# Four graph layers on one core: the last three passes one chunk per step, own products moved to the pass before, slot work and degrees moved forward

**Profile.** How to read it: one execution, slowest core, us unless ns; L and a number is a source line. 1 busy time by engine, 2 the same in 40 slices (tenths; PEclk the granted TensorE clock), 3 DMA queues, 4 the chain that set the end, 5 groups by cost and what they waited for, 6 DMA issues and landing times. The chain is left out here.

```text
span 7886.1 us, 101079 instructions
## 1 busy us (share of the span) xinstructions
PE 5174.8 (66%) x25189; PEld 3631.3 (46%) x25189; DVE 4517.8 (57%) x12620; ACT 2834.5 (36%) x6272; POOL 3790.5 (48%) x3700
## 2 busy tenths in 40 slices
PE   0588845375757767456534444699999766788665
PEld 0466634343435444354333444577777544444333
DVE  3355546487878977666775444566666433333343
ACT  0466633162534525344300222566666311111000
POOL 4565354773553726413657888000000377333577
PEclk9999867697979989778856677899999887888777
DMA  2344355444627364244233333454444466555444
GB/s 69 124 155 137 121 126 166 128 123 143 178 76 243 92 183 143 80 150 150 72 95 113 60 63 56 146 192 189 188 188 187 154 216 217 188 179 177 141 152 128
DMA packets 775304, 1121.37 MB, mean 142 GB/s; under 512 B 116893, under 2 KB 405933, under 8 KB 774991
## 3 DMA queue, kind: packets, MB, share of 16 engines
q1 hardware_dynamic: 386096, 650.79, 25.2%
q0 software_dynamic: 142192, 236.74, 11.8%
q10 hardware_dynamic: 246800, 231.53, 8.6%
HBM read 547.64 MB, written 578.72 MB: 143 GB/s over the span
## 5 line engine op out<-in xcount | busy, mean ns | idle before, releaser
L1353 POOL DMA_INDIRECT source_rows<-hp_table,idxE x980 | 976.8, 997 | 407.4 <-issue 296.2
L2179 POOL COPY sagen_x_kept<-sagen_rx 128x512 f32<-128x512 f32 x98 | 85.8, 914 | 1170.2 <-DVE sagen_fin L2279 1128.2
L2597 ACT ACTIVATE sage_new<-sage_psO,bcol 128x512 f32<-128x512 f32 x245 | 157.7, 684 | 1256.8 <-PE sage_psO L2659 1256.8
L2448 POOL DMA_INDIRECT sage_ring<-hidden_table,idxS x392 | 393.0, 1003 | 432.5 <-DVE sage_gw L2539 287.0
L2658 PE MATMUL sage_psO<-sage_own,Ws 128*128 128x512 f32 x784 | 478.4, 696 | 106.0 <-DVE sage_rows L2560 92.6
L2130 PE MATMUL bysrc_ps<-bysrc_r,bysrc_same 128*128 128x128 f32 x1568 | 293.8, 373 | 356.1 <-ACT bysrc_r L470 351.6
L2549 DVE TENSOR_TENSOR_SCAN sage_agg<-sage_carried,sage_agg,sage_psA 128x512 f32<-128x512 uint8 x245 | 302.6, 1268 | 348.1 <-PE sage_psA L2630 319.2
L2130 PEld LDWEIGHTS bysrc_ps<-bysrc_r,bysrc_same 128*128 128x128 f32 x1568 | 284.7, 285 | 365.4 <-issue 357.9
L2659 PE MATMUL sage_psO<-sage_agg,Wn 128*128 128x512 f32 x784 | 434.5, 638 | 0.0
L2630 PE MATMUL sage_psA<-ident,sage_gw 128*128 128x128 f32 x980 | 173.5, 334 | 296.1 <-DVE sage_gw L2539 296.0
L2539 DVE TENSOR_TENSOR sage_gw<-sage_ring,invdeg 128x1024 f32<-128x1024 f32 (+1 forms) x147 | 151.6, 1044 | 376.0 <-DMA sage_ring<-r_x_table,sage_srcI 215.1
(11 more groups left out here) (404 smaller groups left out, 15119.9 us busy)
## 6 DMA issues: line engine op xcount, KB each, us to landing
hp_table<-chain_hp SPq DMA_DIRECT2D x294, 256.0 KB, 2.4
msg_hd<-hp_table SPq DMA_DIRECT2D x294, 256.0 KB, 2.8
hp_table<-msg_rows ACTq DMA_DIRECT2D x245, 256.0 KB, 4.8
r_x_table<-sagen_rx SPq DMA_DIRECT2D x98, 512.0 KB, 2.6
hidden_table<-sagen_h0row SPq DMA_DIRECT2D x98, 512.0 KB, 2.7
hidden_table<-sagen_h1row SPq DMA_DIRECT2D x98, 512.0 KB, 4.6
h_of_dst_T<-sage_new ACTq DMA_DIRECT2D x196, 256.0 KB, 3.4
hidden_table<-sage_rows ACTq DMA_DIRECT2D x98, 512.0 KB, 4.2
```

The costliest lines, as they stand in the source:

```text
L1353: pool.indirect_dma_start(out=rows[:, m * K4 + k, :], out_offset=None, in_=c.HP[l], in_offset=bass.IndirectOffsetOnAxis(ap=column(c.idxE, ...
L2448: pool.indirect_dma_start(out=ring[b][:, k, :], out_offset=None, in_=table, in_offset=bass.IndirectOffsetOnAxis(ap=column(srcI if s == 0 e ...
```

**Starting point.**

| | us |
|---|---|
| median of 3 runs | 7875.73 (7866.82 to 7880.14) |
| the profiled execution, own time | 7887.85 |
| its span | 7886.1, mean granted clock 0.832 |
| TensorE / VectorE / ScalarE / GpSimd busy | 5174.8 / 4517.8 / 2834.5 / 3790.5 |
| weights stage: VectorE's last instruction | starts at 182.97 |
| first gather of the source chain | starts at 234.5 |
| source chain, last VectorE instruction | starts at 1008.76 |
| degrees, last VectorE instruction | starts at 1037.70 |
| own rows, first load | starts at 1041.3 |
| slot reads | 1306.5 to 1560.7 |
| products of the three SAGE passes | 6247.6 to 7867.4 |

**Computes.**

```python
deg = segment_sum(ones, edge_dst, num_segments=n)
inv_deg = where(deg > 0, 1 / maximum(deg, 1), 0)[:, None]
def sage_conv(h, Ws, Wn, b):
    agg = segment_sum(h[edge_src], edge_dst, num_segments=n)
    return h @ Ws + (agg * inv_deg) @ Wn + b
h = relu(sage_conv(x, Ws0, Wn0, b0))   # 128 -> 256
h = relu(sage_conv(h, Ws1, Wn1, b1))   # 256 -> 256
h = relu(sage_conv(h, Ws2, Wn2, b2))   # 256 -> 128
```

**Modification.**

- `sage_edges`: each engine steps through single chunks instead of pairs, turn-back and row copies are one chunk behind the products, and semaphores count halves of the output. The products of the new rows with the second convolution's Ws (`own_part`) are made in pass 0, stored to DRAM (`h1_own_part_T`) and added by VectorE in pass 1 (`with_part`); pass 0 no longer stores h1 in columns, pass 1 no longer loads it. Pass 1 copies its rows on ScalarE.
- The weights stage gathers 15 destination chunks instead of 22, the source chain the other 34, seven jobs per step, and all 49 slot writes; 27 of the 49 slot reads go to the own-rows stage, 22 stay in the first message pass.
- The degrees go to the end of the weights stage.
- The weight loads go over two queues, the edge features behind them.

```diff
 def prepare_weights(nc, c, w):
...
         def _(sp):
-            sp.wait_ge(S("ea_clear"), 1)
-            ea = w["edge_attr_16"]
-            sp.dma_start(eat[0:qf, :, :], ea[0:qf * 256, :].rearrange("(q j) f -> q j f", j=256)).then_inc(S("ea_in"), 16)
...
-            for dst, src in loads:
+            for dst, src in loads[0::2]:
                 sp.dma_start(dst, src).then_inc(S("w_in"), 16)
+        @block.scalar
+        def _(act):
+            for dst, src in loads[1::2]:
+                act.dma_start(dst, src).then_inc(S("w_in"), 16)
+            act.wait_ge(S("ea_clear"), 1)
+            ea = w["edge_attr_16"]
+            act.dma_start(eat[0:qf, :, :], ea[0:qf * 256, :].rearrange("(q j) f -> q j f", j=256)).then_inc(S("ea_in"), 16)
...
+            jobs.put_rest(pool, c.XD)
+            jobs.all_landed(pool)
...
+            v.wait_ge(S("el"), 5)
+            degrees.vector(v)
...
+            degrees.tensor(pe)
...
-EARLY_DST, EARLY_SLOTS = 22, 14
+EARLY_DST, EARLY_FOUND = 15, 27
...
     def dst_rows(self, pool, table, target, a, b):
...
+            self.waiting.append(m)
+            if len(self.waiting) > deep // 2:
+                self.put(pool, target)
+    def put(self, pool, target):
+        g = self.waiting.pop(0)
+        j = g % self.deep
+        pool.wait_ge(self.S(f"slot{j}"), self.base[j])
+        self.gate(pool)
+        pool.dma_start(edge_rows(target, g), self.ring[j][:]).then_inc(self.S(f"slot{j}"), 16)
+        self.base[j] += 16
...
 def source_chain(nc, c, x):
...
-                ahead = min(d.EM, done + 4)
...
+                ahead = min(d.EM, done + 7)
+                jobs.dst_rows(pool, x, c.XD, done, ahead)
+                if ahead == d.EM:
+                    jobs.put_rest(pool, c.XD)
+                more = min(d.EM, slots + 7 - (ahead - done))
+                jobs.slots_out(pool, slots, more)
+                done, slots = ahead, more
+            jobs.slots_out(pool, slots, d.EM)
...
 def first_own_rows(nc, c):
...
-            jobs.slots_out(pool, EARLY_SLOTS, d.EM)
+            jobs.slots_in(pool, c.found, 0, EARLY_FOUND)
...
 def gat_messages(nc, c, l):
...
-                jobs.slots_in(pool, found)
+                jobs.slots_in(pool, c.found, EARLY_FOUND, d.EM)
...
+def steps(eng, count, body):
+    body(0, 0, False)
+    loops = max((count - 4) // 2, 0)
+    if loops:
+        with eng.Fori(0, loops) as i:
+            body(i * 2 + 1, 1, True)
+            body(i * 2 + 2, 0, True)
+    for g in range(2 * loops + 1, count):
+        body(g, g % 2, True)
...
 def sage_edges(nc, c, s, out):
...
+        @block.sync
...
+                if s == 1:
+                    for o in range(2):
+                        fetch(f"part{o}_", part[o][b][:], chunk(c.PT[o * P:(o + 1) * P, :], g, MAC), "new", (g + 1) * FO, b)
...
+        @block.vector
...
+            def with_part(g, b):
+                for o in range(2):
+                    loaded(v, f"part{o}_", g, b)
+                    v.wait_ge(S("dense"), (g + 2) * FO + o + 1)
+                    v.tensor_tensor(part[o][b][:], psO[o][b][:], part[o][b][:], ALU.add).then_inc(S("whole"), 1)
...
+            def body(g, b, behind):
+                if s == 0 and behind:
+                    row_copies(g - 1, 1 - b)
+                if s == 1:
+                    with_part(g, b)
+                if s == 2 and behind:
+                    result(g - 1, 1 - b)
+                if within(g, 2, EM):
+                    carry(g + 2, b)
+                if within(g, 3, EM):
+                    weigh(g + 3, 1 - b)
...
+        @block.scalar
...
+            def body(g, b, behind):
+                if s == 0:
+                    for o in range(2):
+                        hidden(g, b, o)
+                    if within(g, 2, EM):
+                        own_rows(g + 2, b)
+                    if behind:
+                        rows_stored(g - 1, 1 - b)
+                        own_parts(g - 1, 1 - b)
+                        columns_out(g - 1, 1 - b, "part_kept", "part_out", c.PT, part)
+                if s == 1:
+                    for o in range(2):
+                        if behind:
+                            row_copy(g - 1, 1 - b, o)
+                        hidden(g, b, o)
+                    if behind:
+                        rows_stored(g - 1, 1 - b)
+                    columns_out(g, b, "new", "new_out", c.HT, new)
+                if s == 2:
+                    hidden(g, b, 0)
...
+        @block.tensor
...
+            def own_part(g, b):
+                for o in range(2):
+                    pe.wait_ge(S("rows"), (g + 2) * FO + o + 1)
+                    for f in range(2):
+                        last = pe.matmul(psO[o][b][:], c.Ws[1][:, f, o * P:(o + 1) * P], new[f][b][:], start=(f == 0), stop=(f == 1))
+                    last.then_inc(S("part"), 1)
+            def body(g, b, behind):
+                for o in range(FO):
+                    dense(g, b, o)
+                    if behind:
+                        turned_back(g - 1, 1 - b, o)
+                if within(g, 2, EM):
+                    sums(g + 2, b)
+                if s == 0 and behind:
+                    own_part(g - 1, 1 - b)
...
 def graph_kernel(nc, w, out):
...
         source_chain(nc, c, w["x"])
-        edge_degrees(nc, c)
```

More of the change, by code:

```diff
@@ L253, in prepare_edges, with __init__, start, parts @@
     S.end()
+class Runs:
+    def __init__(self, st, nc, c, S):
+        self.c, self.S = c, S
+        self.low = st.enter_context(nc.sbuf_tensor(f"{S.tag}_low", [4, c.d.QP + 1], F32))
+        self.zero = st.enter_context(nc.sbuf_tensor(f"{S.tag}_zero", [4, c.d.QP + 1], F32))
+        self.back = st.enter_context(nc.sbuf_tensor(f"{S.tag}_back", [4, c.d.QP + 1], F32))
+        self.psE = st.enter_context(nc.psum_tensor(f"{S.tag}_psE", [P, 512], F32))
+        self.psC = st.enter_context(nc.psum_tensor(f"{S.tag}_psC", [P, 512], F32))
+    def start(self, v):
+        S = self.S
+        v.memset(self.low[:], -BIG)
+        v.memset(self.zero[:], 0.0)
+        v.memset(self.back[:], 0.0).then_inc(S("edges_set"), 1)
+        v.wait_ge(S("edges_set"), 1)
+    def parts(self, kind):
+        c, q = self.c, self.c.d.QP
+        if kind == "sum":
+            return c.contF, c.wholeF, c.runF, self.zero, 0.0, ALU.mult, ALU.add
+        if kind == "max":
+            return c.negF, c.negWholeF, c.negRunF, self.low, -BIG, ALU.add, ALU.max
+        return c.contB, c.wholeB, c.runB, self.back, 0.0, ALU.mult, ALU.add
+    def vector(self, v, name, kind, heads, out, vals):
+        S, q = self.S, self.c.d.QP
+        cont, whole, run, ends, init, op0, op1 = self.parts(kind)
+        a = cont[0:q, 0, :]
+        if kind == "spread":
+            for h in range(heads):
+                o, x = out[0:q, h, :], vals[0:q, h, :]
+                last = v.tensor_tensor_scan(o[:, ::-1], a[:, ::-1], x[:, ::-1], init, op0, op1)
+            last.then_inc(S(name + "_y"), 1)
+            v.wait_ge(S(name + "_end"), 1)
+            v.tensor_tensor_scan(ends[0:heads, 0:q][:, ::-1], whole[0:heads, :][:, ::-1], self.psE[0:heads, 0:q][:, ::-1],
+                                 init, op0, op1).then_inc(S(name + "_c"), 1)
+        else:
+            for h in range(heads):
+                last = v.tensor_tensor_scan(out[0:q, h, :], a, vals[0:q, h, :], init, op0, op1)
+            last.then_inc(S(name + "_y"), 1)
+            v.wait_ge(S(name + "_end"), 1)
+            v.tensor_tensor_scan(ends[0:heads, 1:q + 1], whole[0:heads, :], self.psE[0:heads, 0:q],
+                                 init, op0, op1).then_inc(S(name + "_c"), 1)
+        v.wait_ge(S(name + "_carry"), 1)
+        for h in range(heads):
+            last = v.scalar_tensor_tensor(out=out[0:q, h, :], in0=run[0:q, :], scalar=self.psC[0:q, h:h + 1],
+                                          in1=out[0:q, h, :], op0=op0, op1=op1)
+        last.then_inc(S(name), 1)
+        v.wait_ge(S(name), 1)
+    def tensor(self, pe, name, kind, heads, out):
+        S, q, c = self.S, self.c.d.QP, self.c
+        ends = self.parts(kind)[3]
+        pe.wait_ge(S(name + "_y"), 1)
+        edge = 0 if kind == "spread" else 255
+        pe.transpose(self.psE[0:heads, 0:q], out[0:q, 0:heads, edge], c.ident[0:q, 0:q]).then_inc(S(name + "_end"), 1)
+        pe.wait_ge(S(name + "_c"), 1)
+        carried = ends[0:heads, 1:q + 1] if kind == "spread" else ends[0:heads, 0:q]
+        pe.transpose(self.psC[0:q, 0:heads], carried, c.ident[0:heads, 0:heads]).then_inc(S(name + "_carry"), 1)
@@ new lines, with __init__, sb, vector @@
+class Degrees:
+    def __init__(self, st, nc, c, S):
+        def sb(name, h=1):
+            return st.enter_context(nc.sbuf_tensor(f"{S.tag}_{name}", [P, h, 256], F32))
+        self.c, self.S = c, S
+        self.one, self.deg, self.dl, self.deg_all, self.inv = sb("one"), sb("deg"), sb("dl"), sb("deg_all"), sb("inv")
+        self.esum = [sb(f"esum{l}") for l in range(5)]
+        self.runs = Runs(st, nc, c, S)
```

(273 more changed lines are left out.)

199 lines of the change are left out of this document (62 added, 137 removed).

**Outcome.** New time over old: 0.9691, so faster.

The changed kernel took 7631.2 us (7628.53 to 7636.0, four runs) beside 7876.18 us before (7866.82 to 7880.14, four runs): ratio 0.9691, interval 0.9675 to 0.9708, 245 us less. The profiled execution has a span of 7626.6 us against 7886.1, 259.5 us less, at a mean granted clock of 0.85 against 0.832.

A forecast was written before the change was run, and what follows sets the result against it. The prediction took the end to be set by stages running one after another and summed them: -200 + 40 - 30 - 89 - 50 - 29 = -358, hence 7518 us, range 7410 to 7640.

The forecast's parts named there:

- the third pass: Third SAGE pass: it keeps its GpSimd work, eight indirect transfers per chunk, and goes from 546 to 516 us, -30.
- The second pass: Second SAGE pass: without the moved products and with one chunk per step, 400 us expected, -200; transfers alone about 320.
- The first pass: First SAGE pass: takes the products, 474 us of TensorE inside 500, at times bound by TensorE: 540 us, +40.
- The counter-case: First SAGE pass at half the granted clock, near 900 us; second saves only 50; about 8030 us; slower given 0.03.
- Slots: End of the first message pass: reading 27 of 49 chunks earlier removes VectorE's wait for slot reads, -89 us.
- Start: Weights stage: fifteen GpSimd chunks and 21 us of degrees behind the edge scores end it near 185 us, -50.
- Degrees and chain: Degrees block with its barriers goes, -29 us; in the source chain three more gather chunks fit barely, 0.

**Why the prediction was right, and where its sum was not.**

**The main cause.** The change gained 155 to 172 us ahead of the SAGE passes (with these three passes left as before, the kernel took 7726.22 us, 155 less than before) and 279 us in the second of them. What kept it from more is a ring of waits in the third, which went from 544 to 723 us. With nothing altered but the order of GpSimd's queue there (gathers ahead of scatters), the kernel took 7438.9 us (ratio 0.9432 to the kernel before), about 192 us less than the change as it stood.

7631 us lay inside the range, 7410 to 7640, but only because errors in the rebuilt passes partly cancelled: the third came out 209 us longer than forecast (+179 for -30), the second 79 us shorter (-279 for -200) and the first 28 us shorter (+12 for +40). The third pass's error alone would have made 7727 us of the forecast 7518, outside the range. That the time fell inside is luck.

**The step that failed: the third pass.** I wrote that it "keeps its GpSimd work: 546 to 516". The work was kept; GpSimd was busy 405 us before and 387 after. What I did not check was the order in which the two in-order queues ask for one another. After the change VectorE weighs chunk g+3 ahead of the result of chunk g; GpSimd issues the gathers of g+3 behind the scatters of g-1; so result, scatters, gathers, landing and weighing form one chain, 14.66 us per chunk, where GpSimd alone needs 10.3. In pairs the weighing took gathers that had been issued a pair earlier, and the chain stayed open: GpSimd waited 12 us for results in the whole pass, after the change 217. Two runs confirm it: with the gathers ahead of the scatters the pass took 523 us; with the scatters still first, but the weighing two chunks ahead in place of three, 611 us (one run). A count of work per engine cannot show this; the order of the queues can.

A gather's landing counts in such a chain, though its record does not show it: the last gather's record lasts 0.95 us, and the chain of waits has 2.72 us from its start to its landing, with VectorE's weighing 2.85 us behind that start. The Trainium skill (Perfetto Trace Analysis, section "DMA Instruction — SWDGE (GPSIMD)") says that the record of a transfer issued by GpSimd ends when the descriptors are written, not when the data are there; this trace agrees in so far as the landing comes 1.8 us after the record's end.

**The second pass: right in kind, too small.** I expected 600 to 400 us and it went from 603 to 324. I had named the floor, about 320 us of transfers (0.53 of 600), and then kept 80 us above it for waits that did not come: the transfers are now busy 0.94 of 322 us at 329 GB/s. With the products left in place and single-chunk steps alone, the pass took 449 us (one run), with TensorE busy 427 of 445. So the steps (with the row copies moved to ScalarE) gave 154 us and the moved products on top of them 125; I had put the gain on the two together without splitting it. The steps alone did not reach the transfers' bound; whether the moved products would have with pairs was not run.

**The first pass: +12, not +40.** TensorE took over the products (324 to 439 us busy, 150 expected, 115 measured) and the pass stayed with GpSimd: 528 us for 98 groups of four issues, with no gap over 0.3 us between issues from 6060 to 6570, where with the products left in the second pass it took 518. The counter-case, that this denser pass would run near 900 us at half the granted clock, did not come; its granted clock rose from 0.79 to 0.98.

**Slots: right, and a little more.** The wait for the slot reads, 89 us, was forecast to go and went: slot reads to the next pass 267.5 to 173.0 us. The own-rows stage, which I left at 0, also became 15 us shorter; it lost 35 chunks of slot writes and got 27 chunks of reads, but that this is the reason was not tested.

**Start: -44 for -50, about as the sum had it.** The sum let the weights stage, with 15 chunks on GpSimd in place of 22 and the degrees behind the edge scores, end near 185 us. GpSimd's 15 chunks were out of the way by about 130 us, VectorE's last instructions there start at 183.26, and the next stage's first gather at 190.3 in place of 234.5. What the sum did not have is a wait of VectorE for the edge features, 52 us, which now follow the weight loads of their queue: the weights came 73 us earlier (49 for 122), but the edge scores began only 21 us earlier (117.8 us, 138.5 before), and the degrees took these up.

**Degrees and chain: -11 for -29.** The degrees block went, which was worth 25 us (31.8 us between the chain's last VectorE instruction and the own rows before, 6.9 after). But the source chain, where the sum put the added gathers at 0 because they "fit barely", grew from 775 us (234.5 to its last VectorE instruction's end at 1009.5) to 789 (190.3 to 979.3). GpSimd had 202 us of waiting for VectorE in the chain and now has 17; VectorE's later waits for gathers, without the first one of each kernel, went from 31 to 40 us, and its waits for TensorE's products from 56 to 61 us. These two make up the 14 us. That the added gathers and slot writes caused them is likely, but no run tried it alone.

**What to carry to other kernels.**

Before pairs are split into single steps, or work is pulled one chunk further ahead, write down for one chunk which queue waits for which, in the queues' own order: if a producer's queue puts a late store ahead of an early load, and the consumer puts the early use ahead of the late result, the two close a ring whose length, not the busiest engine, sets the pace. The fix can be one swap in one queue: here it was worth 192 us of 7631. Count a bound from every side (issues, TensorE, VectorE, transfers), and expect a step that removes two of them to run into the third.

**What the runs showed of the hardware that was not expected.**

TensorE's granted clock in the same pass changed widely with the work around it. The first SAGE pass had a mean of 0.79 with TensorE busy 324 of 500 us, 0.82 at 348 of 517 (products left in the second pass, single steps), and 0.98 at 439 of 520. A busier pass is not all of it: the third had 0.73 with TensorE busy 325 of 546 us in the kernel before, and 0.81 at 315 of 527 with the gathers first. One period of the changed kernel's third pass shows the two levels behind such a mean, first the timeline, then the windows of the two stretches:

```profile
7195.96 1.97 PE L2713 MATMUL sage_psA<-ident,sage_gw 128*128 128x128 f32 x8 [6.74 <-DVE sage_gw L2565]
...
7197.72 1.92 PE L2731 MATMUL sage_psO<-sage_own,Ws 128*128 128x512 f32 x2
...
7201.06 1.02 PE L2731 MATMUL sage_psO<-sage_own,Ws 128*128 128x512 f32 x2
```

```profile
core 0: us, PE busy (x) PEld busy (x) DVE busy (x) ACT busy (x) POOL busy (x), PEclk, DMA share, GB/s
7195.90:7200.50 4.60, 4.54 (x12) 3.00 (x13) 3.05 (x4) 0.00 (x0) 2.44 (x3) 0.50 0.46 117
7201.50:7203.40 1.90, 1.88 (x8) 0.88 (x6) 0.00 (x0) 0.42 (x1) 1.59 (x2) 1.00 0.23 79
```

After a wait of 6.74 us for a weighing, TensorE worked at a granted clock (PEclk) of 0.50, the lower level, and then at 1.00; products of the same shape took 1.92 and 1.02 us.

The moved products, 92 us more of TensorE's busy time in the first pass at the higher clock (439 for 348), lengthened it by only 10 us (528 against 518): GpSimd's issues set its time, not TensorE.
